# Mask tests of a transformer block: all later groups' masks counted in group 0 and tested once, TensorE's unmasked program written out straight

**Profiler page.** How to read it: one execution, slowest core, us unless ns; L and a number is a source line. 1 busy time by engine, 2 the same in 40 slices (tenths; PEclk the granted TensorE clock), 3 DMA queues, 4 the chain that set the end, 5 groups by cost and what they waited for, 6 DMA issues and landing times.

```text
span 1209.0 us, 21393 instructions
## 1 busy us (share of the span) xinstructions
PE 887.2 (73%) x7624; PEld 713.5 (59%) x7624; DVE 675.5 (56%) x1378; ACT 419.5 (35%) x594; POOL 373.1 (31%) x288
## 2 busy tenths in 40 slices
PE   5177586897768884788748888488783888769587
PEld 4166365676556763577635766357663676657466
DVE  5166645576455852557526576267653566557462
ACT  3153241542424432334314443144340443434242
POOL 4421321434114340243302443024330443224111
PEclk9699786898988988889879898689997988989889
DMA  7961675815847159362594545754555716756431
GB/s 226 126 115 50 97 98 92 147 36 79 108 105 132 53 81 124 78 116 67 80 110 93 100 83 81 93 104 99 94 82 73 142 60 96 96 117 88 69 82 36
DMA packets 179381, 115.08 MB, mean 95 GB/s; under 512 B 15440, under 2 KB 175952, under 8 KB 179280
## 3 DMA queue, kind: packets, MB, share of 16 engines
q1 hardware_dynamic: 178128, 109.38, 54.6%
q0 software_dynamic: 1152, 4.19, 1.2%
HBM read 83.12 MB, written 29.36 MB: 93 GB/s over the span
## 4 chain that ended last, share of the span: by engine, by line
PE 30%; DMA 21%; DVE 19%; issue 15%; SPq 12%; POOL 2%; ACT 2%; DVEq 0%; ACTq 0%; POOLq 0%
DMA qs<-q_scr 11%; SPq L505 7%; PE ps L863 6%; PE ps L1070 5%; PE ps L349 5%; DMA c_raw<-ctxT 5%; DVE mneg L689 5%; PE ps L520 4%; PE ps L850 4%; DMA q_scr<-parts 3%; DVE xn L314 3%; SPq L794 2%; PE ps L625 2%; DVE stats L303 2%; PE ps L609 2%
## 5 line engine op out<-in xcount | busy, mean ns | idle before, releaser
L689 DVE TENSOR_REDUCE mneg<-ps 128x4 f32<-128x512 f32 x256 | 162.8, 685 | 208.3 <-PE ps L520 207.8
L520 PE MATMUL ps<-ks,qs 96*128 96x128 bf16 x1024 | 105.2, 253 | 173.2 <-issue 105.3
L520 PEld LDWEIGHTS ps<-ks,qs 96*128 96x128 bf16 x1024 | 72.3, 113 | 200.5 <-issue 124.5
L765 ACT ACTIVATE prob<-ps 128x1024 f32<-128x1024 f32 x128 | 131.0, 1024 | 96.3 <-PE ps L609 94.4
L1044 POOL TENSOR_TENSOR ew_lo<-ew_raw,ew_hi 128x512 fp32r<-128x512 f32 x64 | 92.0, 1438 | 174.8 <-ACT ew_hi L1039 174.6
L758 ACT ACTIVATE mrow<-ps 32x128 bf16<-32x128 bf16 x64 | 17.0, 266 | 312.1 <-PE ps L589 311.9
L464 POOL TENSOR_TENSOR parts<-pf,parts 128x1024 bf16<-128x1024 f32 x24 | 51.4, 2140 | 237.8 <-DVE parts L446 237.8
L609 PE MATMUL ps<-qs,ks 98*128 98x128 bf16 x1024 | 85.9, 231 | 19.5 <-DMA qs<-mrow 12.8
L625 PE MATMUL ps<-prob,v_sb 128*17 128x128 f32 x2048 | 88.8, 296 | 14.5 <-DVE pvs L703 14.5
L609 PEld LDWEIGHTS ps<-qs,ks 98*128 98x128 bf16 x1024 | 66.8, 104 | 32.4 <-issue 16.4
L899 DVE CAST h_hi<-pf 128x512 fp32r<-128x512 f32 x64 | 44.8, 700 | 61.0 <-ACT pf L886 61.0
(11 more groups left out here) (153 smaller groups left out, 2080.2 us busy)
## 6 DMA issues: line engine op xcount, KB each, us to landing
ks<-k_scr SPq DMA_DIRECT2D x192, 128.0 KB, 7.0
qs<-q_scr SPq DMA_DIRECT2D x192, 128.0 KB, 8.3
ew_raw<-e SPq DMA_DIRECT2D x128, 128.0 KB, 2.8
k_scr<-parts SPq DMA_DIRECT2D x48, 256.0 KB, 2.4
q_scr<-parts SPq DMA_DIRECT2D x48, 256.0 KB, 2.2
c_raw<-ctxT SPq DMA_DIRECT2D x8, 512.0 KB, 10.5
xa<-x SPq DMA_DIRECT2D x8, 512.0 KB, 12.0
out<-xr POOLq DMA_DIRECT2D x7, 512.0 KB, 10.1
```

The source lines that it names most:

```text
L520: mm = pe.matmul(ps[:, n // 4, (n % 4) * P:(n % 4 + 1) * P], qs[0:SR, h, rows], ks[0:SR, h, rows], start=(n % 4 == 0), stop=True, skip_gro ...
L689: dve.tensor_reduce(mneg[:, b % 2, u * UH + 4 * a:u * UH + 4 * (a + 1)], ps[:, a, :].rearrange("p (h k) -> p h k", k=P), AX.X, ALU.max, ne ...
L765: act.activation(prob[:, u, :], ps[:, 2 + 2 * u:4 + 2 * u, :], ACT.Exp).then_inc(s_exp, 1)
```

**Timings so far.**

- median of 3 runs: 1209.47 us (1205.37 to 1215.79)
- profiled execution, span: 1209.0 us
- its time beside the median: 0.5 us below; a single execution
- TensorE, products: 887.2 us busy (73%), 7624 instructions
- VectorE: 675.5 us (56%)
- ScalarE: 419.5 us (35%)
- GpSimd: 373.1 us (31%)
- mean granted TensorE clock: 0.872 of full speed
- DMA: 115.08 MB, mean 95 GB/s

**Computes.**

```python
scores = jnp.einsum('bhqd,bhkd->bhqk', q * scale, k)
scores = scores + ((1.0 - attention_mask) * -10000.0)[:, None, :, :]   # layer 0 only
probs = jax.nn.softmax(scores, axis=-1)
...
x = x + _L0_xattn_ref(_layernorm(x, axis=-1), ctx_1024, mask_BxSxS2_ff1, ...)
x = x + _L0_ffn_ref(_layernorm(x, axis=-1), ...)
x = x + _L1_xattn_ref(_layernorm(x, axis=-1), ctx_1024, ctx_1024, ...)
x = x + _L1_ffn_ref(_layernorm(x, axis=-1), ...)
```

**Change tried.** Three things are changed.

1. **Counting.** The masks of groups 1 to 7 are loaded in group 0 already, into two halves of `acc` (free until the end of group 0) in turn, and counted by VectorE, each into a column of its own: masks 1 and 2 after the attention of layer 0, 3 and 4 before the feed-forward, 5 to 7 after it. The load of mask m from 3 on waits until mask m - 2 is counted. Then one product sums them and one flag is made. The loads of each group's mask into `mask_raw`, which GpSimd uses, stay; the counts in the later groups go.
2. **Testing.** TensorE tests twice instead of eight times: group 0's flag before its attention, and the flag of all later groups before group 1.
3. **TensorE's program.** The unmasked program is written out for all eight groups, without a loop, in the arms that come first in the code. The masked programs, with a loop for groups 2 to 6, stand behind. The test for the general case is made before the last expert instead of after it, with a copy of the last expert in either arm. The other engines keep their loops.

The waits on `s_max` and on `s_att` ahead of `wo_tensor` go too (`wo_tensor` waits for each batch itself). The diff, cut to its core:

```diff
@@ -108,7 +108,8 @@
         mcnt = sb("mcnt", [P, 1])
-        mflag = sb("mflag", [1, 1], I32)
+        mcnts = sb("mcnts", [P, NG - 1])
+        mflag = sb("mflag", [1, 2], I32)
         mneg = sb("mneg", [P, 2, NH])
         mpack = sb("mpack", [P, 2, 2 * NH], BF16)
         mrow = sb("mrow", [2 * NH, 2, P], BF16)
@@ -173,7 +174,10 @@
         s_mfl0 = sem("s_first_mask_flag")
-        s_mfl = sem("s_mask_flag")
+        s_mfl = sem("s_later_masks_flag")
+        s_early = [sem("s_later_mask_staged_a"), sem("s_later_mask_staged_b")]
+        s_ecnt = sem("s_later_mask_counted")
+        s_esum = sem("s_later_masks_summed")
         s_mb = sem("s_mask_bias_steps")
         s_mparts = sem("s_mask_parts")
         s_smm = sem("s_scores_for_max")
@@ -538,29 +542,15 @@
-        def attention_tensor(pe, l, g):
-            v = 2 * g + l
-            if l == 1:
-                attention_products(pe, l, g, False)
-                return
-
-            pe.wait_ge(s_const, CONSTS)
-            if isinstance(g, int) and g == 0:
-                pe.wait_ge(s_mfl0, 1)
-            else:
-                pe.wait_ge(s_mfl, g)
-            flag = pe.value_load(mflag[0:1, 0:1], min_val=0, max_val=P * GT)
-            with pe.If(flag > 0):
-                attention_products(pe, l, g, True)
-                pe.nop()
-            with pe.Else():
-                attention_products(pe, l, g, False)
-                pe.nop()
-
-        def mask_count_tensor(pe, g):
-
-            pe.wait_ge(s_mcnt, g + 1)
+        def first_mask_tensor(pe):
+
+            pe.wait_ge(s_mcnt, 1)
             pe.matmul(ps[0:1, 1, 0:1], mcnt[:], ones[:, 0:1], start=True, stop=True).then_inc(s_mflmm, 1)
+
+        def later_masks_tensor(pe):
+
+            pe.wait_ge(s_ecnt, NG - 1)
+            pe.matmul(ps[0:1, 1, 0:NG - 1], ones[:, 0:1], mcnts[:], start=True, stop=True).then_inc(s_mflmm, 1)
@@ -811,18 +801,41 @@
-        def mask_vector(dve, g):
-            dve.wait_ge(s_mask, 16 * (g + 1))
-
-            dve.wait_ge(s_mflmm, g)
+        def first_mask_vector(dve):
+            dve.wait_ge(s_mask, 16)
             dve.tensor_scalar(mdiff[:], mask_raw[:], 1.0, 0.0, ALU.not_equal, ALU.add,
                               accum_out=mcnt[:]).then_inc(s_mcnt, 1)
-        def mask_flag_vector(dve, g):
-            dve.wait_ge(s_mflmm, g + 1)
-
-            first = isinstance(g, int) and g == 0
-            dve.tensor_copy(mflag[:], ps[0:1, 1, 0:1]).then_inc(s_mfl0 if first else s_mfl, 1)
+        def first_flag_vector(dve):
+            dve.wait_ge(s_mflmm, 1)
+            dve.tensor_copy(mflag[0:1, 0:1], ps[0:1, 1, 0:1]).then_inc(s_mfl0, 1)
+
+        def staged_mask(g):
+
+            return acc[:, 2 * (g % 2):2 * (g % 2) + 2, :].rearrange("p a (b k) -> p (a b) k", k=P)
+
+        def stage_mask_sync(sp, g):
+
+            if g <= 2:
+                sp.wait_ge(s_alpha, 1)
+            else:
+                sp.wait_ge(s_ecnt, g - 2)
+            sp.dma_start(staged_mask(g), mask_g[g]).then_inc(s_early[g % 2], 16)
+
+        def later_mask_vector(dve, g):
+            if g == 1:
+                dve.wait_ge(s_mcnt, 1)
+            else:
+                dve.wait_ge(s_ecnt, g - 1)
+            dve.wait_ge(s_early[g % 2], 16 * ((g + 1) // 2))
+            dve.tensor_scalar(mdiff[:], staged_mask(g), 1.0, 0.0, ALU.not_equal, ALU.add,
+                              accum_out=mcnts[:, g - 1:g]).then_inc(s_ecnt, 1)
+
+        def later_flag_vector(dve):
+            dve.wait_ge(s_mflmm, 2)
+            dve.tensor_reduce(mcnt[0:1, 0:1], ps[0:1, 1, 0:NG - 1], AX.X, ALU.add).then_inc(s_esum, 1)
+            dve.wait_ge(s_esum, 1)
+            dve.tensor_copy(mflag[0:1, 1:2], mcnt[0:1, 0:1]).then_inc(s_mfl, 1)
@@ -1297,6 +1310,9 @@
             def body(g, last):
+                if not g_is_later(g):
+                    for m in (1, 2):
+                        stage_mask_sync(sp, m)
                 attention_sync(sp, 0, g)
                 store_k(1, g)
                 load_k(1, g)
@@ -1305,11 +1321,17 @@
                     sp.dma_start(xa[:], x_g[g + 1]).then_inc(s_x, 16)
-                    sp.wait_ge(s_mcnt, g + 1)
+                    if not g_is_later(g):
+                        for m in (3, 4):
+                            stage_mask_sync(sp, m)
+                        sp.wait_ge(s_mcnt, 1)
                     sp.wait_ge(s_mparts, g + 1)
                     sp.dma_start(mask_raw[:], mask_g[g + 1]).then_inc(s_mask, 16)
                 if g_is_later(g):
                     expert_sync(sp, g - 1, range(RING, IC))
+                if not g_is_later(g):
+                    for m in (5, 6, 7):
+                        stage_mask_sync(sp, m)
                 if not last:
                     store_k(0, g + 1)
                 store_q(sp, 1, g)
@@ -1528,7 +1550,7 @@
             ln_low(dve, 0, xT_hi, xT_lo)
-            mask_vector(dve, 0)
+            first_mask_vector(dve)
@@ -1538,10 +1560,13 @@
             part1_vector(dve, 1, 1)
-            mask_flag_vector(dve, 0)
+            first_flag_vector(dve)
...
                 attention_vector(dve, 0, g)
+                if not g_is_later(g):
+                    later_mask_vector(dve, 1)
+                    later_mask_vector(dve, 2)
                 ln = ln_index(1, g)
                 if g_routes(g):
                     ln_low(dve, ln_index(3, 0), xm_hi, xm_lo)
@@ -1561,7 +1586,13 @@
                     dve.wait_ge(s_alpha, 3)
+                if not g_is_later(g):
+                    later_mask_vector(dve, 3)
+                    later_mask_vector(dve, 4)
                 ffn_vector(dve, g)
+                if not g_is_later(g):
+                    for m in (5, 6, 7):
+                        later_mask_vector(dve, m)
                 ln = ln_index(2, g)
                 dve.wait_ge(s_x2, 2 * (g + 1))
                 ln_stats(dve, xr, ln)
@@ -1592,13 +1623,13 @@
                 if not last:
-                    mask_vector(dve, g + 1)
                     ln_low(dve, ln, xT_hi, xT_lo)
                 if g_is_later(g):
                     expert_low(dve, g - 1, 5)
                 attention_vector(dve, 1, g, column)
                 if not last:
-                    mask_flag_vector(dve, g + 1)
+                    if not g_is_later(g):
+                        later_flag_vector(dve)
                     if g_routes(g):
                         router_count_vector(dve)
                 else:
@@ -1628,7 +1659,7 @@
             pe.wait_ge(s_pev, 2 * KC)
-            mask_count_tensor(pe, 0)
+            first_mask_tensor(pe)
             pe.wait_ge(s_xlo, KC)
             pe.wait_ge(s_ones, 1)
@@ -1642,8 +1673,8 @@
-            def body(g, last):
-                attention_tensor(pe, 0, g)
+            def body(g, last, masked):
+                attention_products(pe, 0, g, masked)
                 pe.wait_ge(s_max, 2 * NU * (2 * g + 1))
                 pe.wait_ge(s_exp, NU * (2 * g + 1))
                 if g_routes(g):
@@ -1699,7 +1730,7 @@
                     q_tensor(pe, 0, g + 1, ln_index(0, g + 1))
-                attention_tensor(pe, 1, g)
+                attention_products(pe, 1, g, False)
                 if not last:
                     pe.wait_ge(s_exp, NU * (2 * g + 2) - 1)
                     key_products(pe, 1, g + 1, 0, 2)
@@ -1709,30 +1740,68 @@
                     key_products(pe, 1, g + 1, 1, 3)
-                    pe.wait_ge(s_max, 2 * NU * (2 * g + 2))
                     if g_routes(g):
+                        pe.wait_ge(s_max, 2 * NU * (2 * g + 2))
                         router_count_tensor(pe)
-                    mask_count_tensor(pe, g + 1)
+                    if not g_is_later(g):
+                        pe.wait_ge(s_max, 2 * NU * (2 * g + 2))
+                        later_masks_tensor(pe)
                 else:
                     expert_up(pe, g, 1)
                 pe.wait_ge(s_exp, NU * (2 * g + 2))
-                pe.wait_ge(s_att, GB * (2 * g + 2))
                 wo_tensor(pe, g)
-            body(0, False)
-            body(1, False)
-            pe.wait_ge(s_carry, 1)
-            with pe.Fori(2, NG - 1) as g:
-                body(g, False)
-            body(NG - 1, True)
-            for i in range(IC):
-                if i + 2 < IC:
-                    expert_up(pe, NE - 1, i + 2)
-                if i == 0:
-                    pe.wait_ge(s_x3, 2 * NG)
-                expert_down(pe, NE - 1, i)
-            pe.wait_ge(s_macc, GB * NE)
-            general(pe, general_tensor)
+            def last_expert():
+                for i in range(IC):
+                    if i + 2 < IC:
+                        expert_up(pe, NE - 1, i + 2)
+                    if i == 0:
+                        pe.wait_ge(s_x3, 2 * NG)
+                    expert_down(pe, NE - 1, i)
+
+            def ending():
+                pe.wait_ge(s_filled, 1)
+                n = pe.value_load(filled[0:1, 0:1], min_val=0, max_val=NE * CAPACITY)
```

(40 more changed lines are left out.)

**Effect.** Faster: a run takes 3.6% less time than it did.

The kernel after takes **1167.97 us** in the median (1162.77 to 1171.97, four runs); the kernel before, run between them, 1211.99 us (1205.37 to 1215.79, four runs). The ratio is 0.9638, with a 95% interval of 0.9594 to 0.9682: faster by 3.6%, or 44 us. The forecast was 1162 us, the range 1146 to 1182. The profiled execution has a span of 1163.0 us, against 1209.0 before, at a granted clock of 0.874 (before 0.872). The gain was forecast at 46.9 us and is 44.0; the other 3 of the 6 us between forecast and measurement are the base, since the sum starts at 1209.0 us and the kernel before has 1212.0 in four runs.

The account below looks back on a forecast made before the run. TensorE was taken to be held by far taken branches at layer 0 attentions, their code fetched behind loads, then by half 1's landing. 1209.0 - 50.4 - 2.5 - 2.0 + 8.0 = 1162.1, so 1162 us; range 1146 to 1182.

Parts of the forecast that it names:

- part 1: At the layer 0 attentions of groups 1 to 7, branch waits of 91.0 us go; waiting for loads leaves 50.4 gained.
- the 2.5: Extra gain over groups 1 to 7, taken between +5 (VectorE clears work during the new wait) and -14 (lower clock).
- The wait at the fifth set: In groups 1 to 7 TensorE waits for half 1 before the attention's fifth set of scores: 5.8 us each.
- the rival with 0.12: Slow after every new wait, by lower clock or late code: 2.2 us for each of seven groups, 1177 us; chance 0.12.
- Part 2: At the kernel's end, the test moves ahead of the last expert and one long jump remains: gain 2.0 us.
- the case that was named as a bound: At the kernel's end, two long jumps stand one behind the other: TensorE done at 1210.5, a loss of 1.6 us.
- Part 3: Mask counts, product and cast leave the later groups, whose next attention waits for loads anyway: gain 0, at most 5 us.
- Part 4: Group 0 gets seven mask loads and seven counts: costs 8.0 us (4 to 11).
- Masks 3 and 4: In group 0 they land late and VectorE stands before its first split of the hidden layer: costs 1.6 us.
- mask 7: After group 0's feed-forward its load waits until mask 5 is counted, delaying the statistics: costs 4.4 us (3 to 6).
- Masks 1 and 2: In group 0 their loads queue ahead of the first row of maxima: costs 2.0 us; their counts are hidden.
- Straight code: Rival: every code block of a straight program is new and fetched late, 69 at 3.0 us, 1369 us; chance 0.04.

Follow-up runs that it names:

- small loads: The kernel before, with half 1 of layer 0's keys and queries loaded for 4 of the 16 heads only in groups 1 to 7; 1156.3 us.
- near target: The kernel before, with the masked copy of the products left out of the test's first arm, so the taken jump lands close by; 1171.4 us.
- unmasked arm first: The kernel before, with the two copies exchanged: the test falls through and a far jump follows the attention's last product; 1191.9 us.
- no counts: The kernel after, without the loads and counts of masks 1 to 7 and without the second test; 1159.5 us.
- loop kept: The kernel after's counts in group 0 and common flag, but TensorE keeps its loop, every group's test and the end branch; 1223.9 us.
- one jump: The kernel after, without the pe.nop() behind each of the nested arms at the end; 1167.7 us.
- after with small loads: The kernel after, with half 1 of layer 0's keys and queries loaded for 4 of the 16 heads only in groups 1 to 7; 1118.6 us.
- five straight traces: Profiled executions of five straight programs with full loads in the old order, the kernel after among them; groups 1 to 6 take 822.5 to 832.2 us.
- that second step: The kernel after with counts moved and a single end jump, and half 1 loaded by heads 0 to 7, then 8 to 15; 1138.0 us.

**Why the prediction was right, and where it was not.**

With the stretches of the table its sum can be checked against more than one trace. To group 1 the kernels without early counts in the old place, load order and loop or not (before, small loads, near target, unmasked arm first, no counts) have 179.9, 178.1, 183.0, 181.9 and 180.2 us, mean 180.6; those with them (after, loop kept, one jump, after with small loads) 190.9, 188.2, 187.2 and 185.0, mean 187.8.

- **Cause and mechanism (part 1): shown.** The far branches at the start of the attention cost the time; a near target takes 0.23 us, the loop kept keeps the time, and the fetch queues behind the data. What was late next was half 1's landing at the fifth set, as worked out, and a quarter of its bytes takes that wait away.
- **Size of part 1: right.** Groups 1 to 6 were put at 4.2 + 4.1 + 10.2 + 9.6 + 10.2 + 9.9 = 48.2 us and 2.1 more as their share of the 2.5. Measured: 876.9 - 827.4 = 49.5 us (44.7 to 54.4). In the one trace that was compared first it is 54.4; part of that is scatter, not a bigger effect. Cut once more, at the start of the fifth set, the two terms come apart. From half 0's landing to the fifth set the six groups take 127.5 us before and 77.9 to 80.4 in the five straight traces, mean 79.5: a gain of 47.9 for the 48.2. From the fifth set to the next landing they take 749.5 before and 744.6 to 752.1 after, mean 747.9: 1.6 for the 2.1, and nearly all the scatter is here. The 2.5 was chosen between +5 and -14, so that this came out is partly luck. The wait at the fifth set was put at 5.8 us and is 6.7 in the mean: in group 3 the first set runs at the high clock now (0.62 us for eight, before 1.03), so TensorE reaches the wait after 5.8 us of work, not 7.0; the landing ends it as foreseen.
- **Clock.** That TensorE would be slow after the new wait was the rival with 0.12; its mechanism is there (the fifth set at 1.03 us), but it takes the place of the slow first set: from the fifth set to the next landing a group is no longer than before (124.6 us in the mean, before 124.9), where the rival had 2.2 us more in each. The prediction's own reason for leaving it out was this one.
- **Part 2, the end: the step failed.** Expected were one jump and 2.0 us gained. Two jumps stand one behind the other, the case that was named as a bound. But its price was not TensorE's: from the last product to the end it was 7.1 us before (1201.9 to 1209.0) and is 7.5 now (1155.5 to 1163.0), since the store that SyncE waits for takes 5.4 instead of 2.9 us. Miss: 2.4 us. With one jump the same stretch is 5.7 us (1155.8 to 1161.5), so a gain of 1.3, not 2.0: here too the store is slower than before (3.6 us).
- **Part 3: 0, borne out** by the loop kept with early counts (876.8 against 876.9 us, one trace each).
- **Part 4: +8.0 expected, +7.2 in the mean of the stretches (187.8 - 180.6; single traces 4.4 to 10.3 above 180.6), +8.5 by the medians** of after and of the run without counts. In the one trace of after it is 11.0. Masks 3 and 4 and mask 7 are as worked out: the end of the feed-forward moved 1.4 us more than what stood before it (forecast 1.6), and the statistics 4.2 us more than that (forecast 4.4). Masks 1 and 2 cost 5.6 us there (the next context lands at 98.7 instead of 93.1 us), not 2.0; but that landing lies at 92.9 to 96.7 us in the ten traces without masks 1 and 2 ahead of it, and at 94.9 to 98.7 in the four with them. The means are 94.8 and 96.7: +1.8. One trace of each would have told of a step mis-sized by 3.6 us that is scatter.
- **Slips in the sums.** The first split of the hidden layer takes 0.42 us where GpSimd's pass is missed, not 0.7, so that term is 1.4, which is what was measured. Mask 7 counted by 117.5 is 4.1 us behind 113.44, not 4.4. Seven times 0.8 is 5.6 (part 3), and 1210.5 lies 1.5 above 1209.0 (part 2). Bounds of -8 and +12 around 1162 give 1154 to 1174, not 1150. With these the forecast moves by 0.5 us.
- **Against a rule.** The Trainium skill (Advanced Engine Details and Errata, Control Flow Timing) puts a compare-and-branch at about 108 ns; that this holds whatever the target was the prediction's reading of it. The traces have 65 to 89 ns for those that fall through, which agrees, 234 ns for the taken one with a near target, about twice as much, and 3.3 to 11.4 us for the far ones; there the measurement decides. The Trainium skill (Runtime: NRT & Kernel Launch, Instruction fetch mechanics) says that a taken branch beyond the two blocks held must fetch first; the pair of near and far target agrees.
- **Straight code does not starve.** 65 packets of 16 KB are fetched, 82 before. In the chain of waits of the kernel after one piece of "issue" is longer than 2 us, 7.15 us at 147.36 in group 0, the wait for data told of above, and the kernel before has the same one (7.18 us at 135.98); the 3.0 us of the earlier trace rows at 191.16 have no counterpart.

**What to carry to other kernels.**

A far taken branch costs what it takes to bring a few packets of code through whatever the DMA queues are moving: look at what stands on the branch's line in the sequencer, then at the traffic beside it, and either put the common arm first and straight, or let the jump fall where little is moved. When such a stall goes, count only to the next landing, and then ask whether the data of that landing can come in the order in which it is read: that second step gave here 24 us on top of 52. And cut several traces at the same events before a step is called too big or too small by a few us: the same stretch differs by 10 us between executions of kernels that don't differ in it.

**What the runs showed of the hardware that was not expected.**

- The price of a far jump by traffic: 8.8 and 9.9 us (medians of tests and closings) behind the full loads, 4.0 and 5.4 us behind a quarter of half 1, 4.2 to 8.0 us after the attention (median 5.1), 3.3 to 5.0 us at the end of the kernels; 0.23 us with a near target.
- Code that is fetched slows data too: with two packets of 16 KB beside it a 512 KB store lands in 5.0 to 5.4 us (four traces), with one in 2.9 to 3.9 (ten). Taking the second jump out brought the store down in both pairs that differ by it alone (5.4 to 3.6, 5.0 to 3.7 us). How 32 KB of code hold up 512 KB of data for so long is not shown.
- A `pe.nop()` behind a nested `If`, at the end of the outer arm, costs a second far jump: 3.7 and 4.8 us with it, one jump of 3.5 us without.
- A DMA of 4 KB on a queue of its own takes 5.4 us beside the loads (mean of fourteen), against 5.6 on the queue of the loads, so a second queue did not bring it past them.
- "issue" in the profile can be a wait for data: some 8 us of it in group 0 end, in all fourteen traces, 0.1 us after a load has landed.
